# Attention of an early-fusion block, rebuilt: scores made twice, projections for two batches at a time

## The chip, the cores and the metric

The kernel runs on one core of a Trainium2 chip. The metric is the device time of one execution in microseconds, from start to end of the program; lower is better.

## What is computed

Eight batches of 164 tokens (36 image patches and 128 text tokens) with 256 features go through one attention layer with 16 heads of width 16, and then through a top-1 mixture of 8 experts. The part that the change touches is the attention. Each head's query and key have 16 entries and 3 more, a "stp" part of the query and a cross product of small projections of key and value, so that a score is a dot product over 19 entries:

```python
q_stp = q @ Wqs.T + bqs
k3 = k @ Wks.T + bks
v3 = v @ Wvs.T + bvs
cross_kv = jnp.cross(k3, v3, axis=-1)
scores = (einsum('bhqd,bhkd->bhqk', q, k) + einsum('bhqc,bhkc->bhqk', q_stp, cross_kv)) * temp
attn = softmax(scores, axis=-1)
out = einsum('bhqk,bhkd->bhqd', attn, v)
h = h + (out.reshape(B, T, D) @ Wo.T + bo)
h = h + ffn(layernorm(h))     # top-1 of 8 experts, hidden width 1024
```

## The kernel before

The program is written by hand for each engine, with semaphores; each engine runs its own list in order. It has four stages.

**Start.** Weights and inputs are loaded, the patches are embedded, and the small matrices of the cross product are folded into the key and value weights. Every projection weight and every normalised row is split into a high part of a rounded fp32 type (`wqh`, `xth`) and the remainder (`wql`, `xtl`). A projection is then three products, high by high, low by high and high by low (`passes`, line 474 in the profile), each over two halves of the 256 features.

**Attention.** The 164 tokens of a batch are two tiles of C = 82 rows. A batch is eight steps of one head pair each, and into step s of batch b the engines weave piece s of the projections of batch b+1: `turn_x` (transposes of the normalised rows), `cross_operands`, `q_groups`, `k_groups`, `v_rows`, and `out_projection` of batch b-1. Q and K leave PSUM as a high part (ScalarE, `high_q`, `high_k`) and a low part (VectorE, `low_q`, `low_k`). DMAs then stack them: 20 rows of `qh`, `ql` and `qh` go under one another in `qb`, and 20 rows of `kh`, `kh` and `kl` in `kb`, two heads in the two halves of the 128 partitions. `kb` has zeros off its diagonal, so one product over 128 rows gives the scores of both heads. The stacking DMAs are issued by the sync engine (SP, lines 314 and 367), and a part of Q's by GpSimd.

A step has this chain. TensorE makes the scores of a head pair with queries on the rows, one matmul for each tile of 82 queries (`scores`, L598, banks 0 and 1). VectorE takes each row's maximum (`find_max`, L1030) and negates it (`negate_max`, L1036). ScalarE makes the exponentials with the negated maximum as bias, one instruction for each head and tile, four a step (`exps`, L824). TensorE turns the probabilities, eight transposes a step (`turn_probs`, L610), ScalarE copies them out of PSUM (`copy_turned`, L814), and TensorE weighs the values (`weigh_values`, L628; columns 16 to 31 of each head in `V` are ones, so that the sums of the exponentials come out as rows). When a group of four heads is done, VectorE spreads the sums (`take_sums`, L1041), inverts them (`invert`, L1045) and multiplies (`normalise`, L1051). Then come the output projection (L512), the sum with the residual rows, the centred rows and the expert gate of the batch.

**Routing.** One chain of small VectorE instructions and a few matmuls sorts the tokens by expert.

**Experts.** 18 tiles of 128 tokens are gathered, multiplied by `W1s` and `W2s` of their expert (L701, L717) and scattered. All of `W1s` is loaded during attention, one expert in each batch; five of eight parts of `W2s` are loaded near its end, and the rest in the routing stage.

Of the kernel before, what the change touches and what calls it, by code (L numbers as in the profile page):

```python
# [44 lines left out]
EB = 3  # L45
ROW = D + 3
# [58 lines left out]
def program(nc, patches, tok_wt, tok_b, pos3, txt, const, late, small, sel, wq, wk, wv, wk_pad, wv_t, wo_t, wo_pad, mq, ma, mb,  # L105
# [5 lines left out]
    with ExitStack() as ctx:  # L111
# [25 lines left out]
        with ExitStack() as st:  # L137
            pat_s = sb("pat_s", [P, KC, B * NIMG], F32, st)
# [10 lines left out]
            bv_cols = sb("bv_cols", [P, 2, C], F32, st)  # L149
            mq_s = sb("mq_s", [P, D], F32, st)  # L150
            ma_s = sb("ma_s", [P, 2, P], F32, st)
            mb_s = sb("mb_s", [P, 2, P], F32, st)
            bo_s = sb("bo_s", [C, D], F32, st)
            sel_s = sb("sel_s", [P, G, P], F32, st)
        W1s = sb("W1s", [P, E, DC, HID])

        with ExitStack() as at:
            wqh, wql = (sb(n, [P, DC, 512], F32R, at) for n in ("wqh", "wql"))
            wkh, wkl = (sb(n, [P, DC, 512], F32R, at) for n in ("wkh", "wkl"))  # L160
            wch, wcl = (sb(n, [P, DC, 2, P], F32R, at) for n in ("wch", "wcl"))
            wvh, wvl = (sb(n, [P, DC, D], F32R, at) for n in ("wvh", "wvl"))
            sel_r = sb("sel_r", [P, G, P], F32R, at)
            qh, ql = (sb(n, [P, G, T], F32R, at) for n in ("qh", "ql"))
            kh, kl = (sb(n, [P, G, T], F32R, at) for n in ("kh", "kl"))
            xth, xtl = (sb(n, [P, DC, T], F32R, at) for n in ("xth", "xtl"))
            prodh, prodl = (sb(n, [P, T], F32R, at) for n in ("prodh", "prodl"))

            wo_s = sb("wo_s", [P, G, D], F32, at)
            qbias = sb("qbias", [P, G], F32, at)  # L170
            cbias = sb("cbias", [P, 2], F32, at)
            obias = sb("obias", [C, D], F32, at)
            xhat = sb("xhat", [P, 2, D], F32, at)
            cross = sb("cross", [P, 2, T], F32, at)
            crossa, prod = cross[:, 0, :], cross[:, 1, :]
            hct = cross[:, :, :].rearrange("p c (x t) -> p (c x) t", x=2)

            qb = sb("qb", [P, 2, H // 2, T], F32R, at)
            kb = sb("kb", [P, 2, H // 2, 2, T], F32R, at)  # L180
            V = sb("V", [P, 2, 2, H, 32], F32, at)
            mx = sb("mx", [C, 8, 2, 2], F32, at)
            negmx = sb("negmx", [C, 8, 2, 2], F32, at)
            pr = sb("pr", [P, 4, 2, 2, T], F32, at)
            prt = sb("prt", [P, 4, 2, T], F32, at)
            den = sb("den", [P, T], F32, at)
            AO = sb("AO", [P, 2, G, T], F32, at)

        W2s = sb("W2s", [P, E, HC, D])  # L190
# [37 lines left out]

        def con(name, rows=P):
            (a, b), held = (CONST[name], cst) if name in CONST else (LATE[name], late_s)  # L230
            return held[0:rows, a:b]
# [5 lines left out]
        ident = con("ident")  # L237

# [5 lines left out]
        pads_zero = sem("pads_zero")  # L244
        emb_ps, emb_done, posb_done = sem("emb_ps"), sem("emb_done"), sem("posb_done")
        fold_ps = sem("fold_ps")
        stats_done, aggr_done, sd_done, rstd_done = (sem(n) for n in ("stats_done", "aggr_done", "sd_done", "rstd_done"))
# [7 lines left out]
        v_ps, v_ok = sem("v_ps"), sem("v_ok")  # L255

        kb_ok = [sem("kb_ok0"), sem("kb_ok1")]
        qb_ok = [[sem("qb_ok00"), sem("qb_ok01")], [sem("qb_ok10"), sem("qb_ok11")]]
        qg_ok = [sem("qg_ok0"), sem("qg_ok1")]
# [22 lines left out]
        def few(b):  # L282
            return isinstance(b, int) and b < 2

        FIRST_ORDER = (0, 1, 2, 3, 4, 6, 7)

# [36 lines left out]
        def _(sp):  # L325
# [82 lines left out]
            for e in range(EARLY_W2):  # L408
                load_w2(e)
# [965 lines left out]
```

## Time and profile before

| | us |
|---|---|
| median of 3 runs | 504.56 (504.16 to 505.42) |
| span of the profiled execution, first to last instruction | 502.5 |
| time of that execution itself | not listed; by the median, 2.1 lies around the span |
| first scores matmul starts | 62.6 |
| last matmuls of the output projection start | 313.4 |
| first product of the experts starts | 341.8 |

The span is 85% TensorE matmul, 49% VectorE and 46% ScalarE. An instruction's duration includes its way through the engine; matmuls overlap, so that what a run of them costs is read from one start to the next.

### The profile page before, as it was taken

Reading aid. Unit: us, or ns where it says so; the run is one execution under the profiler, and the core shown is the slowest. Engines: PE = TensorE matmul, PEld = TensorE weight load, DVE = VectorE, ACT = ScalarE, POOL = GpSimd, SP = SyncE. Lnnn points to the kernel's source line nnn. Section 1 sums busy time; section 2 is a strip of 40 time slices with the busy share of each in tenths; the row PEclk is TensorE's granted clock in tenths of the full one; section 3 lists DMA queues with packets and bytes.
Section 4 is the critical chain, followed back from the end, with each engine's and each line's share of the span. In section 5 each row is a group of like instructions: output and inputs, shape, how many; then the busy total and the mean of one; then the engine's idle time right before and its main releaser. Section 6 shows DMA issues by size and latency. Waiting matters only on the chain.

```text
span 502.5 us, 9193 instructions
## 1 busy us (share of the span) xinstructions
PE 428.0 (85%) x2762; PEld 333.1 (66%) x2763; DVE 244.7 (49%) x752; ACT 233.4 (46%) x609; POOL 99.0 (20%) x121
## 2 busy tenths in 40 slices
PE   2929499799999999999999897328999999999980
PEld 1819478687787888878888664223767676676760
DVE  0352146476666766667757755642333433333320
ACT  1221257565656756567575654102544554544330
POOL 9124003040130401204021000011121313222110
PEclk9965679899999999999999999557999999999996
DMA  8900212154124141241413484651001001010000
GB/s 214 291 15 19 59 24 55 44 202 128 44 64 131 35 142 26 65 127 40 142 23 67 126 289 145 200 174 36 22 26 32 24 29 38 21 42 12 11 0 0
DMA packets 39156, 40.02 MB, mean 80 GB/s; under 512 B 6663, under 2 KB 35190, under 8 KB 39006
## 3 DMA queue, kind: packets, MB, share of 16 engines
q1 hardware_dynamic: 35870, 34.76, 24.4%
q0 software_dynamic: 3264, 5.00, 3.9%
q8 instruction: 10, 0.16, 0.1%
q14 instruction: 12, 0.10, 0.1%
HBM read 26.66 MB, written 3.72 MB: 60 GB/s over the span
## 4 chain that ended last, share of the span: by engine, by line
PE 73%; DVE 7%; ACT 3%; SPq 3%; issue 3%; DMA 1%; POOL 0%; DVEq 0%; ACTq 0%; POOLq 0%
PE bank L474 13%; PE bank L701 13%; PE bank L717 12%; PE bank L610 10%; PE bank L628 7%; PE bank L512 5%; SPq L367 3%; PE bank L708 3%; PE bank L598 3%; ACT pr L824 2%; DVE mx L1030 2%; PE bank L534 1%; DMA kb<-kl 1%; PE bank L526 1%; PE bank L694 1%
## 5 line engine op out<-in xcount | busy, mean ns | idle before, releaser
L824 ACT ACTIVATE pr<-bank,negmx 82x164 f32<-82x164 f32 x256 | 79.9, 390 | 46.2 <-DVE negmx L1036 46.2
L1030 DVE TENSOR_REDUCE mx<-bank 82x2 f32<-82x328 f32 x128 | 57.5, 489 | 63.0 <-PE bank L598 62.8
L610 PE MATMUL bank<-cst,pr 128*82 128x128 f32 x512 | 69.9, 280 | 0.0
L701 PE MATMUL bank<-W1s,xt 128*128 x144 | 67.4, 612 | 0.6 <-ACT xt L866 0.6
L717 PE MATMUL bank<-W2s,ht 128*128 x288 | 65.2, 380 | 2.0 <-ACT ht L873 2.0
L814 ACT ACTIVATE prt<-bank 82x656 f32<-82x656 f32 x64 | 45.8, 715 | 44.1 <-PE bank L610 43.2
L610 PEld LDWEIGHTS bank<-cst,pr 128*82 128x82 f32 x512 | 53.5, 122 | 15.0 <-issue 9.5
L717 PEld LDWEIGHTS bank<-W2s,ht 128*128 128x128 f32 x288 | 53.4, 190 | 9.2 <-issue 2.7
L873 ACT ACTIVATE ht<-bank,b1c 128x128 f32<-128x128 f32 x144 | 39.2, 384 | 33.0 <-PE bank L708 33.0
L628 PE MATMUL bank<-prt,V 128*32 128x164 f32 x512 | 49.0, 311 | 3.6 <-ACT prt L814 3.5
L598 PE MATMUL bank<-kb,qb 128*82 128x328 f32 x128 | 37.8, 365 | 10.7 <-DMA kb<-kl 9.4
L701 PEld LDWEIGHTS bank<-W1s,xt 128*128 128x128 f32 x144 | 26.9, 197 | 28.4 <-issue 28.3
L1193 DVE COPY z<-bank 128x512 f32<-128x512 f32 x36 | 24.9, 692 | 42.6 <-PE bank L701 42.6
L1294 POOL DMA_INDIRECT out<-Y,ids x18 | 18.3, 1016 | 116.0 <-DVE Y L1215 116.0
L1045 DVE RECIPROCAL den<-den 128x164 f32<-128x164 f32 x32 | 37.4, 1170 | 0.7
L1262 POOL TENSOR_TENSOR prodh<-cross,cst 128x164 fp32r<-128x164 f32 x8 | 3.6, 452 | 171.1 <-DVE cross L952 171.1
L628 PEld LDWEIGHTS bank<-prt,V 128*32 128x32 f32 x512 | 25.8, 109 | 16.1 <-issue 7.8
L866 ACT ACTIVATE xt<-bank 128x256 f32<-128x256 f32 x18 | 6.9, 384 | 56.5 <-PE bank L694 56.5
L1287 POOL DMA_INDIRECT hrow<-rows_dram,ids x18 | 17.6, 976 | 75.9 <-issue 75.9
L1210 DVE TENSOR_TENSOR y<-bank,b_s 128x256 f32<-128x256 f32 x18 | 7.6, 425 | 51.0 <-PE bank L717 51.0
L598 PEld LDWEIGHTS bank<-kb,qb 128*82 128x82 f32 x128 | 17.6, 155 | 14.7 <-DMA kb<-kl 7.2
L512 PE MATMUL bank<-wo_s,AO 128*82 128x256 f32 x112 | 25.3, 379 | 0.0
(171 smaller groups left out, 662.3 us busy)
## 6 DMA issues: line engine op xcount, KB each, us to landing
W1s<-in_w SPq DMA_DIRECT2D x8, 1024.0 KB, 5.1
W2s<-in_w SPq DMA_DIRECT2D x8, 1024.0 KB, 8.5
kb<-kh SPq DMA_DIRECT2D x64, 51.2 KB
qb<-qh SPq DMA_DIRECT2D x96, 25.6 KB
kb<-kl SPq DMA_DIRECT2D x32, 51.2 KB
rows_dram<-Hs SPq DMA_DIRECT2D x8, 160.0 KB
qb<-ql SPq DMA_DIRECT2D x48, 25.6 KB
b_s<-in_b SPq DMA_DIRECT2D x1, 1024.0 KB, 5.8
```

What stands on the lines that cost most here:

```text
L474: last = mm(out_ap, w(d), x(d), start=(n == 0), stop=(not more and n == len(terms) - 1))
L512: last = mm(bank[7][0:C, D * c:D * c + D], AO[:, u, g, C * c:C * c + C], wo_s[:, g, :], start=(g == 0), stop=(g == G - 1))
L598: mm(bank[c][0:C, 0:2 * T], qb[:, u, p, C * c:C * c + C], kb[:, u, p, :, :], start=True, stop=True).then_inc(s_ps, 1)
L610: last = nc.tensor.transpose(bank[2 + x][0:C, at_:at_ + P], pr[:, p % 4, c, x, C * k:C * k + C], ident)
L628: last = mm(bank[4 + g % 2][32 * j:32 * j + 32, 0:T], V[:, u, k, h, :], prt[:, h % 4, k, :], start=(k == 0), stop=(k == 1))
L701: last = mm(bank[n][:, :], xt[:, d, :], W1s[:, bass.ds(e, 1), d, 512 * n:512 * n + 512], start=(d == 0), stop=(d == DC - 1))
L717: last = mm(bank[4][:, 0:D], ht[:, k, :], W2s[:, bass.ds(e, 1), k, :], start=(k == 0), stop=(k == HC - 1))
L814: fn(prt[0:C, r:r + 2, :, :].rearrange("p h k (c t) -> p h (k c) t", c=2), pair23[0:C, :, :].rearrange("p h (n t) -> p h n t", t=P)[:, :, ...
L824: last = fn(pr[0:C, p % 4, c, x, :], bank[c][0:C, T * x:T * x + T], ACT.Exp, bias=negmx[:, p, c, x:x + 1])
L873: fn(ht[:, k, :], bank[2 + k // 4][:, P * (k % 4):P * (k % 4) + P], ACT.Silu, bias=b1c[:, k:k + 1]).then_inc(silu_ok, 1)
L1030: v.tensor_reduce(mx[:, p, c, :], bank[c][0:C, 0:2 * T].rearrange("p (h t) -> p h t", h=2), AX.X, ALU.max).then_inc(mx_ok, 1)
L1045: v.reciprocal(den[:, :], den[:, :]).then_inc(rden_ok, 1)
```

## The change

- Scores are made twice. First with queries on the rows, for the maxima alone: four matmuls a step, 57 rows of contraction (three stacks of 19) and 164 columns each (`scores`). VectorE takes all four maxima of the step in one instruction (`find_max`). After four steps TensorE turns the maxima (`turn_maxima`), VectorE negates them into `nm` (`keep_maxima`), and GpSimd issues two DMAs that put them in as row 57 of the stacked queries (`place_maxima`). Row 57 of the stacked keys is ones. Six steps after the first time the scores are made again with keys on the rows and this 58th row (`shifted_scores`), so that they come out with the maximum subtracted and turned. ScalarE makes all exponentials of a step in one instruction (`exps`), and they are the operand of `weigh_values` as they are: `turn_probs`, `copy_turned` and `negate_max` are gone.
- `qb` and `kb` hold two batches; the zeros of `kb` are gone, and so are most memsets.
- Projections are made for two batches (a "duo") at a time, with 328 columns for each matmul, in 16 steps. All stacking DMAs are SP's: 12 for Q and 12 for K in each duo. `high_q` and so on work on 328 columns.
- Values are weighed once in two steps, for four heads together. The sums of a batch's 16 heads are added by GpSimd (`add_sums`), so VectorE inverts once a batch instead of four times, spreads with four shuffles and multiplies once. ScalarE copies the raw result out of PSUM (`keep_sums`).
- ScalarE instead of VectorE makes the normalised rows (`normed`).
- Memory is shared in another way: `W1s` of experts 0 to 3 and all of `W2s` are loaded after the last projections, and `W1s` of experts 5 to 7 and `b2` in the routing stage. The loops over batches are written out.

```diff
-            def scores(b, u, p):
-                    mm(bank[c][0:C, 0:2 * T], qb[:, u, p, C * c:C * c + C], kb[:, u, p, :, :],
-                       start=True, stop=True).then_inc(s_ps, 1)
-            def turn_probs(b, p):
...
+            def scores(m):
+                dd, b, i, p = place(m)
...
+                if m:
+                    pe.wait_ge(mx_ok, m)
+                for c in range(2):
+                    for x in range(2):
+                        r, t0 = 64 * x, T * i
+                        last = mm(bank[x][0:C, T * c:T * c + T], qb[dd % 2][r:r + MROW, p, t0 + C * c:t0 + C * c + C],
+                                  kb[dd % 2][r:r + MROW, p, t0:t0 + T], start=True, stop=True)
+            def shifted_scores(m):
+                if m % 4 == 0:
+                    pe.wait_ge(m_in[m // 4 % 2], shifted(m // 4))
+                if m:
+                    pe.wait_ge(ex_ok, m)
+                for k in range(2):
+                    for x in range(2):
+                        r, t0 = 64 * x, T * i
+                        last = mm(bank[2 + x][0:C, T * k:T * k + T], kb[dd % 2][r:r + MROW + 1, p, t0 + C * k:t0 + C * k + C],
+                                  qb[dd % 2][r:r + MROW + 1, p, t0:t0 + T], start=True, stop=True)
...
+            for n in range(STEPS):                       # tensor engine; STEPS = 72, LAG = 6, PAIRS = 64
+                if n % 4 == 0 and 4 <= n <= PAIRS:
+                    turn_maxima(n // 4 - 1)
+                if 0 <= n - LAG < PAIRS:
+                    shifted_scores(n - LAG)
+                if n % 2 == 0 and 0 < n - LAG - 1 < PAIRS:
+                    weigh_values(n - LAG - 1)
+                if n < PAIRS:
+                    scores(n)
+                pieces(n // 16 + 1, n % 16)
...
+            def find_max(m):
+                dve.wait_ge(s_ps, m + 1)
+                v.tensor_reduce(mx[:, m // 4 % 2, :, :, m % 4].rearrange("q c x -> q x c"),
+                                pair01[0:C, :, 0:T2].rearrange("p x (c t) -> p x c t", c=2), AX.X, ALU.max).then_inc(mx_ok, 1)
+            def normalise(b):
+                v.reciprocal(den[:, :], den[:, :]).then_inc(rd_ok, 1)
+                for g in range(G):
+                    last = v.stream_shuffle(Rb[:, g, :], den[:, :], [SUM_ROW[g]] * 32)
+                v.tensor_tensor(AO[:, :, :], AOraw[:, b % 2, :, :], Rb[:, :, :], ALU.mult).then_inc(ao_ok, 1)
...
+            for n in range(STEPS):                       # vector engine
+                if n % 4 == 0 and 4 <= n <= PAIRS:
+                    keep_maxima(n // 4 - 1)
+                if n < PAIRS:
+                    find_max(n)
+                if n:
+                    pieces((n - 1) // 16 + 1, (n - 1) % 16)
```

The order on TensorE before, in the first batch, around one step with half of the next batch's key projection (`kb` and `qb` are the stacks, `pr` and `prt` the probabilities and their turned copy):

```order
L474 MATMUL bank<-xth,wkh 128x164 x2
L474 MATMUL bank<-xth,wkl 128x164 x2
L474 MATMUL bank<-xtl,wkh 128x164 x2
L558 MATMUL bank<-prodh,sel_r 128x164
L559 MATMUL bank<-prodl,sel_r 128x164
L628 MATMUL bank<-prt,V 32x164 x4
L610 MATMUL bank<-cst,pr 82x128 x8
L598 MATMUL bank<-kb,qb 82x328 x2
```

The same place now (`pt` holds the exponentials, `mx` the maxima):

```order
L482 MATMUL bank<-xtl,wkh 128x328 x2
L533 MATMUL bank<-prodh,sel_r 128x328
L534 MATMUL bank<-prodl,sel_r 128x328
L612 MATMUL bank<-cst,mx 8x82 x2
L628 MATMUL bank<-qb,kb 82x164 x4
L647 MATMUL bank<-pt,V 32x164 x8
L603 MATMUL bank<-kb,qb 82x164 x4
L482 MATMUL bank<-xth,wkh 128x328 x2
```

The eight transposes of each step are gone and the second scores (L628) stand in their place, ahead of the first scores (L603) of a later step. L603 is made of four narrow matmuls instead of two wide ones, and the weighing is one block of eight in two steps.

The order on VectorE before, within a batch, around one group's normalisation:

```order
L1030 TENSOR_REDUCE mx<-bank 82x2
L1041 STREAM_SHUFFLE den<-bank 128x164
L1036 TENSOR_SCALAR negmx<-mx 82x2 x2
L967 ISA
L971 SCALAR_TENSOR_TENSOR kl<-bank,sml,kh 128x164 x2
L1044 ISA
L1045 RECIPROCAL den<-den 128x164
L1051 TENSOR_TENSOR AO<-bank,den 128x164
```

And now, around a batch's normalisation (steps 8 to 11 of a duo):

```order
L1034 TENSOR_REDUCE mx<-bank 82x2x2
L990 SCALAR_TENSOR_TENSOR kl<-bank,sml,kh 128x328
L1049 RECIPROCAL den<-den 128x164
L1052 STREAM_SHUFFLE Rb<-den 128x164 x4
L1057 TENSOR_TENSOR AO<-AOraw,Rb 128x656
L1034 TENSOR_REDUCE mx<-bank 82x2x2 x2
L1004 TENSOR_TENSOR Hs<-bank,Hs 82x512
```

One reciprocal serves a batch, and it stands in one long block with four shuffles and a wide product between two maxima.

The order on SP at the start of attention before:

```order
L358 DMA Hs<-emb 36x256 x8
L314 DMA qb<-qh 20x2x164
L314 DMA qb<-ql 20x2x164
L314 DMA qb<-qh 20x2x164 x2
L314 DMA qb<-ql 20x2x164
L314 DMA qb<-qh 20x2x164
L367 DMA kb<-kh 20x4x164 x8
L367 DMA kb<-kl 20x4x164 x4
```

And now, the end of Q's DMAs and the first of K's:

```order
L365 DMA qb<-ql 19x4x328
L365 DMA qb<-qh 19x4x328
L375 DMA kb<-kh 19x4x328 x2
L375 DMA kb<-kl 19x4x328
L375 DMA kb<-kh 19x4x328 x2
L375 DMA kb<-kl 19x4x328
```

The last three rows' pattern goes on to 12 DMAs of K. Before the first scores SP issued 6 DMAs of Q and 12 of K; now it issues 12 of Q, which wait for all four groups of Q of two batches, and 12 of K behind them.

## Rows read from the trace of the kernel before

**Rows 1.** The page, part 1: busy time, share of the span, instructions

```profile
PE 428.0 (85%) x2762; PEld 333.1 (66%) x2763; DVE 244.7 (49%) x752; ACT 233.4 (46%) x609; POOL 99.0 (20%) x121
```

**Rows 2.** Windows of the stages: length, busy by engine, PEclk, DMA share, GB/s

```profile
35.00:62.50 27.50, 18.45 (x84) 17.71 (x84) 5.27 (x16) 5.46 (x12) 6.01 (x9) 0.56 0.16 35
156.00:187.00 31.00, 30.21 (x257) 25.17 (x256) 21.25 (x71) 19.30 (x52) 5.74 (x9) 1.00 0.29 77
280.00:306.00 26.00, 21.49 (x172) 15.22 (x171) 17.57 (x61) 15.94 (x41) 0.00 (x0) 1.00 0.72 232
341.00:485.00 144.00, 142.87 (x593) 97.74 (x593) 48.86 (x104) 64.46 (x170) 30.82 (x31) 0.98 0.09 24
```

**Rows 3.** Groups of instructions by line and shape: busy, mean ns, idle before

```profile
L824 ACT ACTIVATE pr<-bank,negmx 82x164 f32<-82x164 f32 x256 | 79.9, 390 | 46.2 <-DVE negmx L1036 46.2
L610 PE MATMUL bank<-cst,pr 128*82 128x128 f32 x512 | 69.9, 280 | 0.0
L1030 DVE TENSOR_REDUCE mx<-bank 82x2 f32<-82x328 f32 x128 | 57.5, 489 | 63.0 <-PE bank L598 62.8
L628 PE MATMUL bank<-prt,V 128*32 128x164 f32 x512 | 49.0, 311 | 3.6 <-ACT prt L814 3.5
L814 ACT ACTIVATE prt<-bank 82x656 f32<-82x656 f32 x64 | 45.8, 715 | 44.1 <-PE bank L610 43.2
L1045 DVE RECIPROCAL den<-den 128x164 f32<-128x164 f32 x32 | 37.4, 1170 | 0.7
```

**Rows 4.** Timeline of TensorE: start, duration, engine, line, count [idle before]

```profile
151.82 0.40 PE L474 MATMUL bank<-wvh,xtl 128*82 128x256 f32 x2
152.05 0.40 PE L474 MATMUL bank<-wvl,xth 128*82 128x256 f32 x2
...
165.34 1.08 PE L610 MATMUL bank<-cst,pr 128*82 128x128 f32 x8
166.17 0.54 PE L598 MATMUL bank<-kb,qb 128*82 128x328 f32 x2
166.55 0.35 PE L474 MATMUL bank<-xth,wkh 128*128 128x164 f32 x2
168.39 0.76 PE L628 MATMUL bank<-prt,V 128*32 128x164 f32 x8
169.08 0.82 PEld L610 LDWEIGHTS bank<-cst,pr 128*82 128x82 f32 x8 [0.26 <-ACT pr L824]
```

**Rows 5.** Timeline of SP's queue and TensorE ahead of the first scores

```profile
51.41 6.44 SPq L367 DMA_DIRECT2D kb<-kh  x8
58.71 2.39 SPq L367 DMA_DIRECT2D kb<-kl  x3
62.64 0.84 PE L598 MATMUL bank<-kb,qb 128*82 128x328 f32 x2 [6.86 <-DMA kb<-kl]
```

**Rows 6.** Windows of 3 us in the first projections and the wait behind them

```profile
50.00:53.00 3.00, 3.00 (x16) 3.00 (x16) 0.69 (x2) 0.69 (x2) 0.43 (x1) 0.50 0.19 43
53.00:56.00 3.00, 2.78 (x14) 2.41 (x12) 0.68 (x2) 0.87 (x3) 0.00 (x0) 0.50 0.28 63
92.00:95.00 3.00, 1.77 (x14) 1.29 (x14) 1.36 (x7) 0.02 (x1) 0.00 (x0) 0.84 0.19 41
95.00:98.00 3.00, 3.00 (x19) 2.46 (x15) 2.24 (x4) 2.15 (x6) 0.00 (x0) 0.59 0.15 35
```

**Rows 7.** DMA issues: count, KB each, median us from issue to landing

```profile
W2s<-in_w SPq DMA_DIRECT2D x8, 1024.0 KB, 8.5
qb<-qh POOLq DMA_DIRECT2D x32, 25.6 KB, 1.9
```

**Rows 8.** Timeline: one output projection, the last one's end, first product of the experts

```profile
293.43 3.61 PE L512 MATMUL bank<-wo_s,AO 128*82 128x256 f32 x16
...
313.43 1.09 PE L499 MATMUL bank<-wo_s,AO 128*82 128x256 f32 x4 [2.13 <-DVE AO L1051]
341.76 6.11 PE L701 MATMUL bank<-W1s,xt 128*128 x8 [0.56 <-ACT xt L866]
```

More of the change, by code:

```diff
@@ new lines, in _ @@
+            stack_q(0)
+            stack_k(0)
+            sp.wait_ge(ld_img, 16 * B)
+            load_w1(4)
+            stack_q(1)
+            stack_k(1)
+            write_rows(0)
+            stack_q(2)
+            stack_k(2)
+            write_rows(1)
+            write_rows(2)
+            stack_q(3)
+            stack_k(3)
+            write_rows(3)
+            sp.wait_ge(v_ok, B)
+            for e in range(4):
+                load_w1(e)
+            sp.wait_ge(qs_in[1], stacked(3))
@@ L547, in k_groups @@
-            def k_groups(pb, half):
-                if half == 1 and not first(pb):
-                    pe.wait_ge(ql_ok, 2 * pb + 1)
-                if half == 0:
-                    pe.wait_ge(prods_ok, pb + 1)
-                for x in range(2):
-                    g = 2 * half + x
-                    o = piece_bank(pb, f"k{half}")[:, T * x:T * x + T]
-                    passes(o, lambda d: wkh[:, d, P * g:P * g + P], lambda d: wkl[:, d, P * g:P * g + P],
-                           lambda d: xth[:, d, :], lambda d: xtl[:, d, :], more=True)
-                    mm(o, sel_r[:, g, :], prodh[:, :], start=False, stop=False)
-                    last = mm(o, sel_r[:, g, :], prodl[:, :], start=False, stop=True)
-                last.then_inc(k_ps, 1)
@@ new lines, in _ @@
+            act.wait_ge(nmr_ok, 1)
+            normed(0)
+            normed(1)
+            act.wait_ge(parts_done, 1)
+            act.wait_ge(v_ones, 1)
+            for r in range(16):
+                pieces(0, r)
+            for n in range(STEPS):
+                if 0 <= n - LAG < PAIRS:
+                    exps(n - LAG)
+                if n % 2 == 0 and 0 < n - LAG - 1 < PAIRS - 8:
+                    keep_sums(n - LAG - 1)
+                if n:
+                    pieces((n - 1) // 16 + 1, (n - 1) % 16)
@@ L965, in low_k, with low_x @@
[L965 to L974 removed]
+            def low_x(dd, i):
+                dve.wait_ge(xth_ok, 2 * dd + i + 1)
+                v.tensor_tensor(xtl[:, :, T * i:T * i + T], bank[5 + i][:, 0:T2].rearrange("p (d t) -> p d t", d=DC),
+                                xth[:, :, T * i:T * i + T].bitcast(F32), ALU.subtract).then_inc(xtl_ok, 1)
@@ new lines, in _ @@
+            for r in range(16):
+                pieces(0, r)
+            for n in range(STEPS):
+                if n % 4 == 0 and 4 <= n <= PAIRS:
+                    keep_maxima(n // 4 - 1)
+                if n < PAIRS:
+                    find_max(n)
+                if n:
+                    pieces((n - 1) // 16 + 1, (n - 1) % 16)
+                if n % 2 == 0 and n - LAG - 1 > PAIRS - 8:
+                    normalise_last((n - LAG - 1 - PAIRS + 8) // 2)
+            copy_gate(B - 2)
```

906 lines of the change are left out of this document (435 added, 471 removed).

## The prediction

> **What bounds the kernel now.** The page's first part says TensorE: 85% of the span, twice VectorE's share [rows 1]. A share over stages with different limits is not enough, so the windows come next. In a full batch TensorE is busy 30.2 of 31.0 us at a PEclk of 1.00, VectorE 21.3 and ScalarE 19.3; in the last batch, without projections, 21.5 of 26 [rows 2]. So a batch costs what its matmuls cost, and ScalarE's and VectorE's waits are for TensorE. The timeline shows what they are, from start to start: the eight transposes (L610) 0.83 us, the two scores 0.38, a key group pair 1.84 for 16 matmuls (0.115 each), the weighing 0.69 [rows 4], one output projection 3.45 (the row's 3.61 with its last matmul's way) [rows 8]. For two batches: 16 transposing blocks 13.3, 16 scores 6.1, 160 projection matmuls 18.4, 16 weighings 11.0, two output projections 6.9, small ones about 5: 60.7, and the windows give 60.4 busy of 62.0.
>
> The stage ahead of it is not TensorE's. From 51.4 us SP issues K's DMAs one behind the other, eight in 6.44 us (0.81 each), and the first scores start at 62.6, after 6.86 us without a matmul [rows 5]. The expert stage is full of matmuls (142.9 of 144) [rows 2]; the change leaves it alone.
>
> **The change, term by term.** I sum against the profiled span of 502.5; the runs' median is 2.1 above it, and I keep that difference. The measure is the time at which the last output projection ends: now 313.4 + 1.1 = 314.5 [rows 8].
>
> *Start, to the first scores: 71 (now 62.6).* Projections begin at about 38.5 as now. All of Q for two batches must be done before SP begins: cross operands and Q are 36 matmuls of 328 columns. PEclk is 0.50 there [rows 6]; at 328 columns I take 0.14 us at full clock and 0.27 at half, partly each, and with the waits for ScalarE and VectorE between reused banks Q ends at 49. SP then issues 12 DMAs of Q and 12 of K, 24 times 0.81 = 19.5, if a DMA of 76 pieces takes what one of 80 takes now; K is ready before its turn. The last issue ends at 68.5 and lands 2.3 later, as it does now (61.1, scores at 62.6, is 1.5; I use the 1.9 of a small copy [rows 7] and a little): 71. Bounds: 69 with the full clock at once, 74 with half throughout.
>
> *TensorE in two full batches (16 steps).* No row shows a score matmul of 57 rows and 164 columns. The nearest are L628, eight of 164 columns in 0.76 with a last duration of 0.31, so 0.064 apart, and L474, 0.115 apart with 128 weight columns [rows 3, 4]; with 82 weight columns it is nearer to the first, and I take 0.07. Two blocks of four in each of 16 steps: 9.0. The weighing is unchanged in number, 16 instructions in two steps: 8 times 16 times 0.064 = 8.2. Projections of Q, K and cross: 68 matmuls at 0.14 (256 columns are 0.117 apart [rows 4]; by columns 328 are 0.15, and L598's pair has 0.17 between starts) = 9.5; values 24 at 0.117 = 2.8. Output 6.9. Turned maxima, rows and gate 3. Together 39.4. Then the order: from the last of L628 to the next block's start there is 0.24 where matmuls otherwise follow at 0.064 to 0.115 (its load waits 0.26) [rows 4], so a change between narrow and full blocks costs about 0.18. Now there are two such changes in a step, inside the numbers above; after it there are about three in each step, 48 times 0.18 = 8.6. TensorE: 48, against 60.4.
>
 [...]
>
> *Waits in those 16 steps: about 9.* The new chains I walked in order on the three engines. VectorE's maximum of 656 columns is, from 0.489 for 328 and 0.16 fixed, 0.82. Each score block waits for the maximum of the step before, hidden by TensorE's other work except in bare steps. Standing out: the cross operands wait for a maximum and two low parts (2.1); the fourth Q group for the first low part (0.8); turned rows for the bank and the centred rows (1.1 and 1.5); the second output projection for `normalise`, which is now 1.17 + 4 times 0.3 + 0.84 and gaps, 3.6 in one block behind a maximum (1.7); turned maxima and their negation, twice 1.0. Sum 9.2. VectorE itself has 16 times 0.82, 8 low parts at 0.55, two normalisations 7.2 and the rest 8: 33 of it, and ScalarE 16 exponentials at 0.72 by the L814 row's width [rows 3] and as much again: 24. Neither becomes the bound. So 57 for two batches, now 62. Bounds: 50 (no waits stand out, order changes free of charge) and 63 (order changes at 0.3, 0.115 a score).
>
> *The four parts of attention.* Steps 0 to 15 have duo 1's projections but no output: TensorE 33, waits 6, and some 3 from half clock, since no matmul runs from about 54 to 71 (after such waits the rows at 92 to 98 show 0.84 and 0.59 [rows 6]): 42. SP's 24 DMAs for duo 1 end in the same 42. Steps 16 to 47: 2 times 57 = 114. Steps 48 to 71 have no projections: scores 10.6, weighing 12.3, four output projections 13.9, small ones 3.5, order 8: 48; waits 21 (two output projections behind `normalise`, bare steps bound by scores 0.5, maximum 0.82 and two hand-overs of 0.1, about 1.5 a step, and the last batch's groups, each with shuffle, reciprocal and product, 2.1, ahead of the next weighing): 69. Sum: 71 + 42 + 114 + 69 = 296, against 314.5: 18.5 less.
>
> *Costs at nothing.* The two DMAs of the maxima: GpSimd issues at 0.6 each and they land 1.9 later [rows 7], with the transposes and the negation 4.3 after the last maximum; the shifted scores stand two steps later, which is 5 to 7 us where there is other work. In bare steps of 1.6 it is 3.2, and 1 us shows; that is in the waits. Without cover each of 16 costs up to 4. Loads at the end: 12 MB behind the last stack, at 232 GB/s in the window now [rows 2] 52 us, for which there are 69 and more. Then three parts of W1 and `b2` (4 MB, 17 us) are issued when the last gate is done, 5.6 behind the last output matmul, and the first expert product comes 27.2 behind it [rows 8]: 4 us to spare.
>
> So the span is 502.5 - 18.5 = 484, the time **486**.
>
> **The rivals.**
> *Blocks run side by side (faster, 468).* The two halves of a score block lie in different rows of the array and different banks, and the weighing goes round four column groups. If both overlap, scores cost half (-4.5 for two batches) and the weighing down to half (-4): 8.5 for 16 steps, over 72 steps 30 of work, of which half is in front of waits and gives nothing: 15 to 18 less than forecast. For it: the output projection takes 3.45/16 = 0.216 for 256 fp32 columns, by columns 0.138 for 164 [rows 8], and L628 needs 0.064 for them. Against: starts no closer than 0.064 stand anywhere in the rows. The Trainium skill (TensorE: Matmul & The Clock Gate, Part 3) says that matmuls in different row groups run at once; it would support this case.
> *Half clock (slower, 520).* TensorE now idles a sixth of the time in many small waits. The row at 50 to 53 shows matmuls of this rounded type back to back, 3.00 of 3.00 busy, at 0.50, and after a wait with 1.77 of 3 busy the clock went to 0.59 [rows 6]. TensorE's work in attention after the start is some 32 + 96 + 48 = 176; each us of it at half clock costs another, less what waits absorb. It ends even with before once 19 of 176 are run at half; with a third (59, of which 53 shows) it is 520 or a little above, and all of it would be over 580. Against: the last batch now has 21.5 of 26 busy at 1.00 [rows 2].
> *Maxima and waits heavier (496).* Under the loads at the end the two small DMAs land at 4 to 5 instead of 1.9 (a 1 MB load takes 8.5 [rows 7]), four times 3, or every in-order wait is a fifth longer: 8 to 12 more.
> *No change (504).* As the last, with order changes at 0.3 and the score matmuls at 0.115, both upper bounds: 63 for two batches.
>
> **How the numbers follow.** Forecast (476 to 494) 0.42; side by side 0.22; heavier 0.17; no change 0.04 within 0.3% (1.5 us, about what a measurement here can tell) and 0.03 on its slow side; half clock 0.12. Faster by more than 0.3% is 0.81, same 0.04, slower 0.15. The range for 8 in 10 leaves out most of the half clock and the far end of side by side: 464 to 506.
>
> **What would show it.** Right: no L610 and no negations; first scores at 71; two batches (from one duo's first scores to the next) in 57, TensorE near 48 busy at 1.00; the last output matmul at about 296 and experts' first product 27 behind it. Side by side: score blocks of four under 0.2 from start to start. Half clock: PEclk under 0.9 in the windows of attention. Wrong altogether if the first product of the experts waits for W1, or if shifted scores wait for DMAs in every fourth step.

## The result, and the profile after

| | us |
|---|---|
| before, median of 3 runs | 504.56 |
| after, median of 3 runs | 780.49 (779.55 to 780.53) |
| ratio, 95% interval | 1.546 (1.543 to 1.549) |
| predicted | 486 (464 to 506) |

Times are medians over all runs of a kernel; a run over 1.5% above the fastest of its kernel counts as slow, and only the kernels with 476.02 and 470.36 further down have such runs, two of four each.

The changed kernel is 55% slower, far outside the range and on the other side. The page's first part, which answers to [rows 1], and some of its later rows say where to look. Columns of the second fence: line, engine, operation, busy time, mean ns, idle time before and what ended it.

```profile
span 778.7 us, 7098 instructions
PE 376.2 (48%) x2394; PEld 271.0 (35%) x2395; DVE 201.8 (26%) x483; ACT 166.3 (21%) x361; POOL 87.2 (11%) x116
...
PE 33%; SPq 26%; issue 21%; DMA 11%; DVE 8%; ACT 1%; POOL 0%; ACTq 0%; DVEq 0%; POOLq 0%
```

```profile
L603 PE MATMUL bank<-kb,qb 57*82 57x164 f32 x256 | 27.7, 301 | 307.1 <-issue 204.4
L1034 DVE TENSOR_REDUCE mx<-bank 82x4 f32<-82x656 f32 x64 | 53.6, 838 | 401.5 <-PE bank L603 401.4
```

TensorE's work did fall, from 428.0 to 376.2, and VectorE's and ScalarE's with it. But TensorE stands idle for half of the span, 307.1 of it ahead of L603, the first scores of a step. A quarter of the chain of work is SP's queue, which had 3% of it before. The timeline of that queue, in the place of [rows 5] (start, duration, line, count), shows where the time goes:

```profile
50.54 0.70 SPq L365 DMA_DIRECT2D qb<-qh  x1
51.28 0.63 SPq L365 DMA_DIRECT2D qb<-ql  x1
51.96 6.47 SPq L365 DMA_DIRECT2D qb<-qh  x2
58.47 4.17 SPq L365 DMA_DIRECT2D qb<-ql  x1
...
91.07 8.56 SPq L375 DMA_DIRECT2D kb<-kh  x2
...
136.24 4.21 SPq L375 DMA_DIRECT2D kb<-kl  x1
...
255.36 4.31 SPq L375 DMA_DIRECT2D kb<-kl  x1
```

The first two stacking DMAs are issued in 0.7 each; from the fourth on each takes SP about 4 (8.56 for a row of two). The last line is the last K DMA of the second pair of batches. On TensorE (in brackets the idle time before and its releaser) the first scores wait until 152.6, and at the first scores of each of the next three pairs of batches it stops again, for 71, 66 and 67:

```profile
152.58 0.56 PE L603 MATMUL bank<-kb,qb 57*82 57x164 f32 x4 [94.97 <-DMA kb<-kl]
...
270.58 0.57 PE L603 MATMUL bank<-kb,qb 57*82 57x164 f32 x4 [71.06 <-issue]
...
394.24 0.57 PE L603 MATMUL bank<-kb,qb 57*82 57x164 f32 x4 [66.02 <-issue]
...
520.43 0.57 PE L603 MATMUL bank<-kb,qb 57*82 57x164 f32 x4 [67.29 <-issue]
```

The four waits make 299 of the 307. For the last three the profile names no releaser ("issue"); what SP does meanwhile says it: its last K issue ends at 140.5 and the first scores start at 152.6, 12 later, and for the second pair of batches these are 259.7 and 270.6, 11 later. Windows of after, with columns as in [rows 2]: two in which SP issues and nothing else works, and the experts, which answer to the last row of [rows 2] and haven't changed.

```profile
60.00:90.00 30.00, 0.00 (x0) 0.00 (x0) 0.00 (x0) 0.00 (x0) 0.00 (x0) 0.52 0.07 24
221.00:270.00 49.00, 0.00 (x0) 0.00 (x0) 0.00 (x0) 0.00 (x0) 0.00 (x0) 0.50 0.07 25
620.00:764.00 144.00, 142.31 (x594) 97.35 (x592) 49.01 (x104) 65.44 (x175) 29.99 (x31) 0.98 0.09 23
```

The column before the last is the one to read. While SP is busy with nothing but these DMAs, the mean share of the 16 DMA engines is 0.07, at 24 GB/s. One engine of 16 at work would give 1/16 = 0.06. A stacking DMA of 97.4 KB at 24 GB/s takes about 4.1, and the 22 issues from 51.96 to 140.49 take 4.0 each: SP issues no faster than that transfer goes. That it waits for room in the queue is my reading of this.

### The profile page after: what moved, and what is told of

The parts are those of the page before. It is cut to its first block, busy times and chain, and to the rows that moved or that the text cites. A ratio compares the mean times of both kernels' runs of the same rounds, so it can differ in the third digit from the quotient of the medians.

```text
span 778.7 us, 7098 instructions
## 1 busy us (share of the span) xinstructions
PE 376.2 (48%) x2394; PEld 271.0 (35%) x2395; DVE 201.8 (26%) x483; ACT 166.3 (21%) x361; POOL 87.2 (11%) x116
## 4 chain that ended last, share of the span: by engine, by line
PE 33%; SPq 26%; issue 21%; DMA 11%; DVE 8%; ACT 1%; POOL 0%; ACTq 0%; DVEq 0%; POOLq 0%
SPq L365 19%; PE bank L731 8%; PE bank L747 8%; SPq L375 6%; DMA qb<-qh 6%; PE bank L482 4%; PE bank L560 3%; DMA kb<-kl 2%; PE bank L738 2%; DVE mx L1034 2%; DMA qb<-nm 1%; PE bank L446 1%; PE bank L647 1%; PE bank L603 1%; DMA tokb_s<-in_tok_b 1%
## 5 line engine op out<-in xcount | busy, mean ns | idle before, releaser
L603 PE MATMUL bank<-kb,qb 57*82 57x164 f32 x256 | 27.7, 301 | 307.1 <-issue 204.4
L1034 DVE TENSOR_REDUCE mx<-bank 82x4 f32<-82x656 f32 x64 | 53.6, 838 | 401.5 <-PE bank L603 401.4
L603 PEld LDWEIGHTS bank<-kb,qb 57*82 57x82 f32 x256 | 18.0, 183 | 320.4 <-issue 311.3
L837 ACT ACTIVATE pt<-bank 82x656 f32<-82x656 f32 x64 | 45.7, 714 | 340.1 <-PE bank L628 340.0
L560 PE MATMUL bank<-wo_s,AO 128*82 128x256 f32 x112 | 35.0, 481 | 3.9 <-DVE AO L1057 3.9
L628 PE MATMUL bank<-qb,kb 58*82 58x164 f32 x256 | 28.7, 310 | 16.7 <-DMA qb<-nm 15.0
L1276 POOL DMA_DIRECT2D qb<-nm x32 | 17.0, 535 | 175.7 <-DVE nm L1042 175.7
L647 PE MATMUL bank<-pt,V 82*32 82x164 f32 x512 | 32.3, 384 | 0.7 <-DVE AOraw L1069 0.6
L628 PEld LDWEIGHTS bank<-qb,kb 58*82 58x82 f32 x256 | 17.8, 183 | 28.7 <-DMA qb<-nm 17.9
L560 PEld LDWEIGHTS bank<-wo_s,AO 128*82 128x82 f32 x112 | 21.5, 199 | 15.6 <-issue 6.7
## 6 DMA issues: line engine op xcount, KB each, us to landing
qb<-qh SPq DMA_DIRECT2D x32, 97.4 KB
kb<-kh SPq DMA_DIRECT2D x32, 97.4 KB
qb<-ql SPq DMA_DIRECT2D x16, 97.4 KB
kb<-kl SPq DMA_DIRECT2D x16, 97.4 KB
```

The costliest lines, as they stand in the source:

```text
L560: last = mm(bank[6][0:C, D * c:D * c + D], AO[:, g, C * c:C * c + C], wo_s[:, g, :], start=(g == 0), stop=(g == G - 1))
L603: last = mm(bank[x][0:C, T * c:T * c + T], qb[dd % 2][r:r + MROW, p, t0 + C * c:t0 + C * c + C], kb[dd % 2][r:r + MROW, p, t0:t0 + T], sta ...
L628: last = mm(bank[2 + x][0:C, T * k:T * k + T], kb[dd % 2][r:r + MROW + 1, p, t0 + C * k:t0 + C * k + C], qb[dd % 2][r:r + MROW + 1, p, t0: ...
L647: last = mm(bank[4][32 * j:32 * j + 32, 0:T], V[0:C, b % 3, k, 4 * g + j, :], pt[0:C, (m - 1 + j // 2) % 4, j % 2, k, :], start=(k == 0), ...
L837: fn(pt[0:C, m % 4, :, :, :].rearrange("p x k t -> p x (k t)"), pair23[0:C, :, 0:T2], ACT.Exp).then_inc(ex_ok, 1)
L1034: v.tensor_reduce(mx[:, m // 4 % 2, :, :, m % 4].rearrange("q c x -> q x c"), pair01[0:C, :, 0:T2].rearrange("p x (c t) -> p x c t", c=2), ...
```

## The experiments

The stacks have 19 rows for each part instead of 20 (16 entries of a head and 3, where before there was one row of padding more). Three accounts of the slow DMA were possible: the 19 rows (the work is dealt out by rows, and 19 rows deal to one engine), the doubled width of a row (four pieces of 1312 bytes instead of shorter ones), or a count of pieces, 76, that isn't a multiple of 16. The kernel before was run beside each of them: medians 504.49, 504.26 and 504.50 in the three groups of runs. Each group ran on its own chip, and the 20-row kernel below ran in the first group only.

**20 rows.** The changed kernel with one number changed; the 20th row is padding, as before the change.

```diff
-HR = HD + 3
+HR = HD + 4
```

> The changed kernel with 20 rows instead of 19 in each stacked part (HR = 20; the 20th is zero on both sides, so the maximum's row moves from 57 to 60). Each stacking DMA then carries 80 pieces of 1312 bytes instead of 76. Theory A, the number of rows of a DMA sets how many of the 16 DMA engines carry it, and 19 puts it on one: issue falls from about 4.0 us to 0.8, the stalls of 70 to 95 us ahead of each two batches go, and the time is 478 (465 to 492). Theory B, the DMAs are slow because they carry two batches, 97 KB in pieces of 1312 bytes: nothing changes, 780 or a little more. Of my prediction this tests all the terms but that one: first scores at 71, two batches in 52 to 58.

Measured: 488.38 (486.71 to 489.21), 0.967 of before (0.965 to 0.970). One row more in each stack takes 292 off. SP's queue, then TensorE behind it, and the window in which only these DMAs work:

```profile
50.90 0.86 SPq L365 DMA_DIRECT2D qb<-qh  x1
51.81 0.77 SPq L365 DMA_DIRECT2D qb<-ql  x1
...
69.65 0.77 SPq L375 DMA_DIRECT2D kb<-kl  x1
...
72.91 0.57 PE L603 MATMUL bank<-kb,qb 60*82 60x164 f32 x4 [14.95 <-DMA kb<-kl]
```

```profile
60.00:70.00 10.00, 0.00 (x0) 0.00 (x0) 0.00 (x0) 0.00 (x0) 0.00 (x0) 0.60 0.57 129
```

An issue takes 0.77 again, the share is 0.57 (some nine engines of 16 at work) and the rate 129 GB/s instead of 24. The difference between the two kernels lies wholly where the stacks are waited for. First scores of the four pairs of batches stand at 152.58, 270.58, 394.24 and 520.43 with 19 rows, and at 72.91, 115.86, 171.53 and 228.91 with 20: 79.7, 75.0, 68.0 and 68.8 more, 291.5 in all, and behind the last one 0.8 is left.

**21 rows.** `HR = HD + 5`: 84 pieces, not a multiple of 16.

> The changed kernel with 21 rows in each stacked part (two of them zero). 21 rows are 84 pieces, as little a multiple of 16 as 76 are, and 21 has the divisor 7. Theory A in the form that the largest divisor of the rows up to 16 is the number of engines: 7 engines, a DMA of 107 KB needs 0.65 us, less than an issue, so the time is that of 20 rows (within 5 us). Theory C, the number of pieces must be a multiple of 16 or share a factor with it: 84 and 16 share 4, 76 and 16 share 4 too, so it is as slow as 19 rows, 780 and more.

Measured: 490.40, one run. SP issues in 0.78. The window at 60 to 70 shows fewer engines at work than with 20 rows, but enough:

```profile
60.00:70.00 10.00, 0.00 (x0) 0.00 (x0) 0.00 (x0) 0.00 (x0) 0.00 (x0) 0.53 0.46 136
```

The account by the count of pieces falls. Shares of 0.07, 0.57 and 0.46 for 19, 20 and 21 rows go with 1, 10 and 7, the largest divisors of the row counts up to 16 (1/16 = 0.06, 10/16 = 0.63, 7/16 = 0.44). With 21 rows the last 1.6 of that window already hold a load of W1; from 60 to 68 the shares are 0.58 with 20 rows and 0.42 with 21, both a little under these fractions. The Trainium skill (DMA: Bandwidth & Descriptors, Why a DMA increments its semaphore by 16 and not by 1) states this as a rule: a DMA uses the largest number of engines up to 16 that divides the slowest dimension of both its sides. The three windows agree with that rule.

**The kernel before with 19 rows.** Its rows keep their old width, so the doubled width is out of it.

```diff
-        HR = 20
+        HR = 19
```

> The kernel before with 19 instead of 20 rows in its stacking DMAs and nothing else (row 57 to 59 of each half stay zero). Theory A: each DMA goes at 24 GB/s through one engine, 2.0 us for the 49 KB of K and 1.0 for the 24 KB of Q, 12 and 18 to 24 of them in a batch: 43 us or more a batch instead of 31, so 600 (570 to 640). Theory B, the double width is to blame: 504 to 506 as before.

Measured: 692.57 (690.74 to 696.07), 1.374 of before (1.369 to 1.379): the direction was expected, the size was not (600, at most 640), and what the 93 beyond 600 are was not taken apart. In the kernel before itself the same number costs 188. The account by width falls. Its K stacks, half as many bytes each, are issued in 2.1 instead of 0.77, and the share is that of one engine:

```profile
L367 SPq DMA_DIRECT2D kb<-kh x64: 624/2126/3207, 51.0 to 444.4; - x64
...
60.00:90.00 30.00, 4.86 (x18) 3.70 (x18) 2.61 (x9) 2.76 (x9) 0.00 (x0) 0.50 0.07 22
```

**19 rows in 16 and 3.** The changed kernel; each stacking DMA is cut in two, one of 16 rows and one of 3. Layout and bytes are those of the slow kernel, and SP issues twice as many.

```diff
+                        for lo, hi in ((0, 16), (16, HR)):
```

> The changed kernel with 19 rows, each stacking DMA split into one of 16 rows and one of 3. Theory A: 16 engines for the large part and 3 for the small one (15 KB, 0.2 us), so no DMA waits for data, but SP issues 48 instead of 24 for two batches: 48 times 0.6 to 0.8, 29 to 38 us, still hidden behind two batches except ahead of the first scores, which start at about 85: 495 (480 to 515). Theory B: the same bytes in the same pieces, 780. Theory C: 64 pieces and 12: the first fast, the second on 4 engines, as A.

Measured: 518.65, one run, a little over what was expected. SP issues in 0.7 each, 48 in a pair of batches. So neither the memory layout nor the number of rows in the stack is slow, only the number of rows in one DMA.

That settles the cause. The other runs take up the rivals of the prediction on the 20-row kernel, the base from here on.

**K's first stacks issued by GpSimd.** At the start SP issues 12 of Q and GpSimd 12 of K, at the same time.

```diff
-            stack_k(0)
...
+            put_k(pool, 0)
```

> The 20-row kernel with one move: the 12 stacking DMAs of K for the first two batches are issued by GpSimd and the 12 of Q by SP, at the same time, where SP issued all 24. In the 20-row kernel SP's row runs from 50.9 to the issue at 69.65, 24 at 0.77 to 0.81, and the first scores start at 72.9. Theory (the start is SP's issue time, since the DMAs land behind the last issue): SP's 12 end about 9.5 earlier, GpSimd's issue its 12 in about the same time once the low parts of K are there; first scores at 63 to 65, time about 480 (488.4 less 8 to 9). Rival (the DMAs share the engines, share 0.57 at 60 to 70 in the 20-row kernel, so twice as many at once each take longer): first scores at 68 to 70, time 484 to 486. Under 0.3% apart would say that something else sets the start.

Measured: 486.89 (486.52 to 487.57), against 488.38 (486.71 to 489.21) on another chip: no clear gain. First scores stand at 70.39, 2.5 earlier, where 9.5 were to be had from issue time. Even the 2.5 are not this edit's. SP's queue begins at 48.45 here and at 50.90 in the 20-row kernel, because TensorE got its full clock sooner in the projections of this execution. Windows 40 to 50 of the 20-row kernel and of this one (TensorE busy, PEclk, DMA share, GB/s), then the two ends of the start here:

```profile
40.00:50.00 10.00, 9.38 (x39) 0.58 0.00 0
40.00:50.00 10.00, 9.36 (x53) 0.87 0.00 1
```

```profile
48.45 0.86 SPq L384 DMA_DIRECT2D qb<-qh  x1
...
70.39 0.56 PE L614 MATMUL bank<-kb,qb 60*82 60x164 f32 x4 [14.89 <-DMA kb<-kl]
```

From SP's first issue to the first scores it is 21.9 here and 22.0 with one issuer. The last issue of K does end 9 earlier (61.4 instead of 70.4), but K's DMAs now take 6.6 to 8.6 to land. The window 60 to 70 shows why:

```profile
60.00:70.00 10.00, 0.00 (x0) 0.00 (x0) 0.00 (x0) 0.00 (x0) 3.86 (x5) 0.50 1.01 167
```

All 16 engines are busy. The rival held as far as its mechanism goes: the DMA engines become the bound, and the two issuers only change who waits. A 1 MB load of W1, which SP issues at 59.92, is in that window too; how much of the 8.6 is its doing was not separated. (From 54 to 59, with the stacks alone, the share is 0.87.)

**Experts' loads spread out.** 12 loads of W1 and W2, one in every second step from step 40 on, and `b2` behind the writes of the rows.

```diff
+            for k in range(12):
+                sp.wait_ge(st_ps, 40 + 2 * k)
```

> The 20-row kernel with one move: the 12 loads of the experts' weights that SP issues from the last stack on are spread out, one in every second step from step 40 on, and b2 goes behind the writes of the rows. In the 20-row kernel the DMA share is 1.00 to 1.09 there, the maxima's small DMAs land in up to 5.4 instead of 2.1, three waits of TensorE for them are 3.79, 1.91 and 2.58, and the write of the last table lands after 9.08. Theory (heavier maxima DMAs under the loads, a rival of my prediction): the three waits shrink to under 1, 5 to 8 us less, and the last table's way to the experts loses a few more: 480 to 484. Rival (the waits are only taken over by the next one in bare steps, VectorE's maximum): 487 to 489. Slower than 489 if the last loads now come too late for the first expert product.

Measured: 485.08 (482.40 to 487.75). The waits for the maxima's DMAs are 7.4 in all instead of 9.6, and the longest is 4.0 instead of 3.8:

```profile
PE bank L630 <- DMA qb<-nm: 7.4, 4, 4.0
```

The four executions are 487.62, 487.75, 482.53 and 482.40, with granted clocks of 0.82, 0.82, 0.84 and 0.84. The times go with the clock, with the loads spread in all four, so that 3 between such medians isn't shown to be the loads' doing. Inconclusive.

**TensorE kept busy in its waits.** The next runs add matmuls whose result nothing uses, identity times a constant. First 32 of 256 columns ahead of the first scores and 123 of 128 columns ahead of cross operands, output projections, turned rows, and in steps with few projections or none. A few waits of TensorE are added or moved with them, so that they fall into the gaps.

```diff
+            def keep_busy(count, b):
+                for _ in range(count):
+                    mm(bank[b][:, 0:P], ident, con("full"), start=True, stop=True)
```

> The 20-row kernel with matmuls added whose result nothing uses, put where TensorE waits: 32 of 256 columns ahead of the first scores, three or six of 128 columns ahead of cross operands, output projections, turned rows and in bare steps. Nothing else is changed. Theory (half clock, a rival of my prediction, is part of what the 20-row kernel lost: its windows of 10 us from 70 to 300 show 0.50 to 1.00, some 81 us of TensorE's busy time at half): the granted clock of attention rises to nearly 1.00 and the time falls by 8 to 20, to 468 to 480. Rival (the waits for VectorE and ScalarE set the pace, so a slow matmul only fills a wait): the clock rises and the time stays at 486 to 490. If the clock doesn't rise, the added work costs up to 5 us.

Measured: 473.55 (472.04 to 474.54), 0.937 of before (0.933 to 0.941): added work makes the kernel 14.8 faster than the 20-row kernel, and some 12 faster than the two others that ran beside it on this chip (486.89 and 485.08). Windows of 10 us of TensorE (busy, PEclk, DMA share, GB/s), first of the 20-row kernel:

```profile
70.00:80.00 10.00, 5.34 (x27) 0.50 0.41 131
80.00:90.00 10.00, 8.26 (x46) 0.71 0.00 1
...
160.00:170.00 10.00, 6.96 (x60) 0.66 0.01 2
170.00:180.00 10.00, 8.04 (x58) 0.56 0.01 1
180.00:190.00 10.00, 10.00 (x70) 0.76 0.03 8
```

and the same times here:

```profile
70.00:80.00 10.00, 7.45 (x54) 1.00 0.44 133
80.00:90.00 10.00, 9.19 (x70) 1.00 0.04 7
...
160.00:170.00 10.00, 9.06 (x86) 0.83 0.01 2
170.00:180.00 10.00, 10.00 (x95) 1.00 0.07 18
180.00:190.00 10.00, 9.32 (x91) 1.00 0.25 53
```

The clock was granted at its lower level (0.50, 1.2 GHz) after waits of some microseconds and stayed there while TensorE was full again (10.00 of 10.00 busy at 0.76 on the mean). Half clock, the slower rival of the prediction, was real. Since the time fell, the waits for VectorE and ScalarE alone didn't set the pace.

**All three.** The three moves together, 16 instead of 32 matmuls ahead of the first scores.

> The three moves together on the 20-row kernel: K's first stacks issued by GpSimd, the experts' loads spread out, matmuls whose result nothing uses in TensorE's waits (16 instead of 32 ahead of the first scores). If the three gains add: 488.4 less 8, 5 and 10, some 465 (460 to 472), faster than both kernels. If the half clock and the waits hide each other, the gains don't add: 472 to 480.

Measured: 476.02 (468.96 to 478.08). The gains don't add in the median; the single times, 468.96, 475.45, 476.60 and 478.08, lie too far apart to say more. Sixteen matmuls end too early: in the execution with 476.60 the first scores still wait 8.4 for their DMA, and the window at 70 to 80 is at 0.66.

**Control: the kernel before kept busy.** 15 matmuls of 256 columns in its one long wait, 6.86 ahead of the first scores.

> Control: the kernel before, with 15 matmuls of 256 columns whose result nothing uses ahead of its first scores, where TensorE waits 6.86 for K's DMA; nothing else. Before shows a granted clock of 0.84 and 0.59 in the windows at 92 to 98 and 0.92 over the span. Theory (the kernel before loses little to the clock, as it has few waits; what such matmuls gave the 20-row kernel is a price that the change brought): 500 to 503, 1 to 4 less. Rival (half clock costs both kernels the same, so the 14.8 that they gave is no part of the change's account): 492 or less. If the wait is not filled in time and the first scores come later: 504 to 506.

Measured: 505.01 (503.68 to 505.75, 10 runs), 0.9998 of before (0.998 to 1.002). The 1 to 4 that I expected did not come. The clock of its window at 60 to 70 rises from 0.50 to 0.74, but the first scores start only 0.3 earlier and their waits for ScalarE grow from 1.2 to 2.1. The kernel before ran at 0.98 between its first scores and its last output projection, so it had little to win. That figure, against 0.76 for the same stretch with 20 rows, is what shows the clock as a price of the rebuilt attention; the control filled one wait only.

**Only the start.** The 20-row kernel with the 32 matmuls ahead of the first scores alone.

> The 20-row kernel with only the 32 matmuls of 256 columns ahead of the first scores, none of the others of the kernel that had 473.55. In that kernel the first shifted scores stood 3.8 earlier than in the 20-row kernel, those of step 32 were 11.8 earlier and those of step 60 13.6. If each stretch's clock stands by itself, only the first part comes: 484 to 485. If the clock once at full carries through the later waits: 478 or less. If the clock falls again at the next waits and the later stretches shift against it: 486 to 489.

Measured: 485.90 (482.88 to 487.02). In the profiled execution (482.88) the first scores start 2.7 earlier, at 70.21, but so does SP's queue by 2.6, as in the run with GpSimd. The stretch from 80 to 90 is at 1.00, but 100 to 120 at 0.66, behind waits for VectorE and for a maxima DMA. A clock once high doesn't carry through later waits.

**The maxima's waits too.** The kernel with 473.55 and 46 more, ahead of the five shifted scores that wait for the maxima's DMAs. The wait for the exponentials moves ahead of them.

```diff
+WARM = {8: 10, 44: 12, 48: 12, 52: 6, 60: 6}
+                if m in WARM:
+                    keep_busy(WARM[m], 2)
```

> The kernel with 473.55 and 46 more such matmuls of 128 columns, ahead of the five shifted scores that waited for the maxima's DMAs there (steps 8, 44, 48, 52, 60: waits of 2.13, 2.60, 2.54, 0.92 and 1.23). After each of the first three its clock fell to 0.50 for 8 to 12, some 25 of TensorE's busy time in all. Theory (each us at half costs up to another): clock at 1.00 there, 465 to 469. Rival (in these stretches VectorE's maxima and the DMAs set the pace): 472 to 475.

Measured: 470.36 by the median, 34 less than before; its four executions are 465.49, 467.63, 473.09 and 474.26, at granted clocks of 0.939, 0.932, 0.920 and 0.916. They line up: the higher the clock, the shorter. Two of them fit the theory and two the rival, inside the range of the kernel with 473.55 (472.04 to 474.54), so that the 3 between the two medians aren't shown to be this edit's. Attention, from its first scores to the last output projection, here, in the 20-row kernel and in the kernel before:

```profile
72.30:283.50 211.20, 195.34 (x1894) 0.96 0.38 107
```

```profile
73.00:303.50 230.50, 182.43 (x1568) 0.76 0.35 98
```

```profile
62.60:314.50 251.90, 237.76 (x1952) 0.98 0.34 96
```

**And the loads spread out on top.**

> The last with the experts' loads spread out as in the kernel that had 485.08, so that the maxima's DMAs land sooner and the last table's write too: 1 to 4 less than the last, 462 to 468. The best kernel of these runs if the theories hold. If the spread loads come too late for the experts, or collide with the later writes: no gain, or 1 to 3 more.

Measured: 471.09 (466.87 to 473.15), 0.931 of before (0.925 to 0.938). No gain over the last one that these runs can tell. With 465.8 and 469.1 for the profiled spans and waits for the maxima's DMAs of 2.0 and 0.9, what was left there was small.

## Why the prediction was wrong

**The step that failed** is in the start: "SP then issues 12 DMAs of Q and 12 of K, 24 times 0.81 = 19.5, if a DMA of 76 pieces takes what one of 80 takes now". It doesn't. With 19 rows it takes 4.0, at the share of one engine, and 24 of them with their landing took 102.0 (50.54 to 152.58) where 22 (49 to 71) was forecast. The same step then fails three times more without my having named it: "SP's 24 DMAs for duo 1 end in the same 42" carried the 0.81 into every pair of batches, where the stacks take about 100 with their landing and TensorE stands for 66 to 71. Together they are the 292 between 780.5 and 488.4. I had set out bounds for every cost that no row showed but gave none for this one; I took five per cent fewer pieces for the same price, though one DMA carries nearly twice the bytes of a K DMA before (97.4 KB, 51.2 KB before), and looked at the number of pieces and not at the number of rows. No rival had SP's queue in it, so that the range had no place for 780. An upper bound was to be had from the DMA columns, whose share is a mean over 16 engines: 43 GB/s at 0.19 [rows 6] is some 14 GB/s for each busy engine, and 97.4 KB through one engine at that rate would take 7 (an estimate).

**The other terms**, read from the 20-row kernel, in which that step holds:

| stretch | forecast | 20 rows |
|---|---|---|
| first scores start | 71 | 72.9 |
| steps 0 to 15 | 42 | 43.0 |
| steps 16 to 47 | 114 | 113.1 |
| steps 48 to the last output projection's end | 69 | 74.5 |
| from there to the experts' first product | 27.2 | 23.7 |
| experts and end, to the end of the span | 160.7 | 159.2 |
| span | 484 | 486.4 |

The experts' row of the forecast is what the span of before leaves behind its first product at 341.8. All terms are near, partly by luck: 5.5 too little for steps 48 to 71 and 3.5 too much for the routing stage nearly cancel, and inside the steps 16 to 47 two errors do. Of the 3.5, 2.4 lie in TensorE's wait for `xn`, ahead of the experts, 4.6 instead of the 7.0 of before; why was not looked into. In the start SP's first issue came at 50.9 where I had 49; in executions whose projections got the full clock sooner it came at 48.4.

*Side by side (my rival, 468)* came true in part. Starts in the 20-row kernel at full clock:

```profile
104.27 0.77 PE L647 MATMUL bank<-pt,V 82*32 82x164 f32 x16
104.97 0.39 PE L603 MATMUL bank<-kb,qb 60*82 60x164 f32 x4
105.19 0.34 PE L628 MATMUL bank<-qb,kb 61*82 61x164 f32 x4
...
114.85 0.38 PE L628 MATMUL bank<-qb,kb 61*82 61x164 f32 x4
115.16 0.77 PE L647 MATMUL bank<-pt,V 82*32 82x164 f32 x16
```

A block of four scores takes 0.22 to the start of another such block, where the forecast had 0.28, and 0.31 to the start of the weighing, so that a change costs about 0.09 where I had 0.18. The sixteen of the weighing take 0.70 with the change behind them, 0.044 apart, where [rows 4] had 0.064 for matmuls of such columns. So half is left of the 8.6 for order changes, and a third of the weighing didn't exist. The mark that I had set for this rival, score blocks under 0.2, was just missed; the mechanism shows best in the weighing. TensorE's work in the second sixteen steps at full clock was, in the kernel with 470.36, 50.64 busy of which 6.68 was added matmuls: 44, against my 48. With 9 less for scores (2.0), weighing (2.6) and changes (4.3) I should have found 39, so that some 5 lie in what I had costed too low (the last matmul's way at the end of each block counts as busy here, and the cross operands and small blocks); I haven't split them. The Trainium skill (TensorE: Matmul & The Clock Gate, Part 3) says that matmuls in different parts of the array run at once; the 0.044 against 0.064 goes that way, the scores' 0.055 shows little of it.

*Half clock (my rival, 520)* came true in part too. From first scores to last output projection the 20-row kernel has a mean clock of 0.76, the kernel before 0.98. With two levels, 1 and 0.5, a mean of 0.76 puts nearly half of that stretch at the lower one (an estimate), more than the third that the rival had. Filling the waits gave back 14.8, and 18 by the median with the maxima's waits, far less than the rival's 53; its own sum was off too, as 486 and 53 are 539 and not 520. Of the forecast's "TensorE near 48 busy at 1.00" the 48 came out (46 and 48 in the two halves of steps 16 to 47) and the 1.00 did not (0.84 and 0.82). So the 57 for two batches (56.5 measured) was right by its sum and wrong by its parts, which is luck: TensorE had less work than I reckoned, and did it at a lower clock. The bounds beside it don't come out of my terms either. Order changes at 0.3 alone make 63, and with 0.115 a score it is nearly 69; without waits and changes 39 are left, not 50.

*Heavier waits and maxima DMAs (my rival, 496).* They landed in 2.1 at the median and 5.4 at most, and cost TensorE 9.6 in four waits, three of them (3.79, 1.91, 2.58) behind step 48. That is enough for the 5.5 by which my 69 was too short, but the clock had its part as well. Windows of that stretch in the 20-row kernel and in the kernel with 470.36, where the waits are filled:

```profile
229.00:303.50 74.50, 53.00 (x432) 0.66 0.54 177
```

```profile
212.50:283.50 71.00, 65.33 (x625) 0.93 0.57 186
```

The second takes 3.5 less, at 0.93 instead of 0.66, with the same DMAs. How the 5.5 divide is not shown. The waits in steps without projections were as forecast: 0.75 and 0.94 behind VectorE's maximum, which took 0.838 (forecast 0.82).

*Costs at nothing.* The experts' first product did not wait for W1, and the loads at the end were hidden. They may have a cost elsewhere, in the delay of the small DMAs, which the run with spread loads left open.

## What to carry to other kernels

The number of rows in a DMA is a size of its own, beside its bytes and pieces: look at it, and if it is a prime or has only small divisors, pad it or cut it (here 19 was slow, and 20, 21 and 16 with 3 were not), and look in the profile for a DMA share near 1/16 while a queue is busy. When a change takes work off the engine that bounds and leaves many short waits behind, read the granted clock of those stretches before and after; here the 20-row kernel gained 16 on the kernel before and the ones with filled waits 31 to 34, so about half was lost there, and matmuls that compute nothing brought it back. A cost that no row shows needs an upper bound even when it looks smaller than the one it replaces.

## What the runs showed of the hardware

- Stacking DMAs between two places in on-chip memory: 19 rows, share 0.07 and 24 GB/s; 20 rows, 0.57 and 129; 21 rows, 0.42 and 132 (from 60 to 68). That is some 21, 14 and 20 GB/s for each busy engine (an estimate). Two queues together reached 0.87 and 147 from 54 to 59, and 1.01 and 167 with a 1 MB load beside them.
- A DMA's issue took 0.63 to 0.86 on SP for the first two of 19 rows and for all of 20, and from the fourth of 19 rows on about 4.0, as long as the transfer. In such a stretch the issue time is a reading of the transfer's rate.
- GpSimd's issue of the same DMA took 0.61.
- In the kernel with 473.55 TensorE was granted 0.50 behind waits of 2.1 and 2.6, and it stayed there in windows of 2.00 busy of 2.00. With these waits filled by matmuls that nothing uses, the windows 100 to 120 and 216 to 236 ran at 1.00.
- Executions of one kernel on one chip differed by up to 1.9% (465.49 to 474.26) with the granted clock, where the kernel before, at a steady clock, stayed within 0.6%.
